# Graph kernel: dot attention, its layer norm and the edge messages in one block, with part of the gathers issued during dot

## What was changed

- The edges are sorted into 50 bins: first those whose source lies in the first 10 node tiles, by destination tile, then the others. The list takes 54 groups (864 tiles), of which the message stage uses at most 856.
- Dot attention, the layer norm after it and the message stage are one block. When the outputs of the first 10 tiles are done (after the second of five blocks of dot), VectorE normalizes these tiles between the tiles of the third block, and they are stored. GpSimd gathers the first 16 groups from them, and their rows are written to memory, to be read back in the message stage. The rest of the layer norm (15 tiles) and its store follow dot.
- In the message stage the groups are visited in a new order: two early ones, then in turn two that are gathered now and one early one, then the rest. The source lists of all groups are made during dot.
- The 11 scatter groups of dot go to the tables (5 groups in all) and to the layers (19 each). The scatter's lists are loaded group by group.
- In the attention layers the maxima of the next block end three runs ahead of it, not two, and are spread over all 12 runs.
- Dot's count tables have a ring of 2, not 3, and ScalarE's queue loads them; the message stage has rings of 3, not 4.

```diff
-FIRST_TILES = ()
+FIRST_TILES = (10,)
...
-TABLE_GROUPS = (0, 3)
-LAYER_GROUPS = ((3, 19), (19, 35), (35, 51))
-DOT_GROUPS = (51, 62)
+USED_TILES = -(-((ET * P + BINS * (P - 1)) // P) // 4) * 4
+EARLY_GROUPS = 16
+TABLE_GROUPS = (0, 5)
+LAYER_GROUPS = ((5, 24), (24, 43), (43, 62))
...
+                    step(nc.vector.tensor_scalar(need_f[:], tile_id[:], tile_end[:, NT - 1:NT], None, ALU.is_ge))
+                    nc.vector.tensor_scalar(need_i[:], need_f[:], 16.0, 16.0, ALU.mult, ALU.add).then_inc(column_made, 1)
...
-    slot = sb("slot", [P, count * G], i32)
-    ends = sb("ends", [P, count * G, 2])
+    LISTS = 4
+    slot = sb("slot", [P, LISTS, G], i32)
+    ends = sb("ends", [P, LISTS, G, 2])
...
-        pool.dma_start(slot[:], edges["slot"][:, first * G:last * G]).then_inc(tables_loaded, 16)
-        pool.dma_start(ends[:], edges["ends"][:, first * G:last * G, :]).then_inc(tables_loaded, 16)
...
+            g, k, m = first + i, i % STAGES, i % LISTS
+            pool.dma_start(slot[:, m, :], edges["slot"][:, g * G:(g + 1) * G]).then_inc(list_loaded[m], 16)
+            pool.dma_start(ends[:, m, :, :], edges["ends"][:, g * G:(g + 1) * G, :]).then_inc(list_loaded[m], 16)
...
-        MAX_RUNS = RUNS - AHEAD
+        EARLY = AHEAD + 1
...
+        max_begin = lambda j: max((j - 1) * RUNS - EARLY, 0)
+        max_stop = lambda j: j * RUNS - EARLY
+        max_block = lambda r: next((j for j in range(1, BLOCKS) if r < max_stop(j)), None)
+
+        def max_until(r):
+
+            j = max_block(r)
+            if j is None:
+                return max_end(BLOCKS - 1)
+            return max_first(j) + BLOCK_TILES[j] * MAX_PER * (r + 1 - max_begin(j)) // (max_stop(j) - max_begin(j))
...
-                    if run == MAX_RUNS - 1 and j + 1 < BLOCKS:
+                    if run == RUNS - EARLY - 1 and j + 1 < BLOCKS:
...
-def dot_attend(nc, a, x, ident, xT, hx, log_counts, y, edges):
+def dot_and_messages(nc, a, x, ident, xT, hx, log_counts, y, xtab, edges):
...
+        FIRST = FIRST_TILES[0]
+        FIRST_BLOCK = FIRST // BT - 1
...
+        norm_parts = (slice(0, FIRST), slice(FIRST, NT))
...
+        XG = 4
+        E_BUFS = W_BUFS
+        M_BUFS = 3
...
+        chunks_in = lambda g: (min((g + 1) * TB, USED_TILES) - g * TB) // CT
+        visits = [0, 1]
+        for e in range(2, EARLY_GROUPS):
+            visits += [EARLY_GROUPS + 2 * (e - 2), EARLY_GROUPS + 2 * (e - 2) + 1, e]
+        visits += range(EARLY_GROUPS + 2 * (EARLY_GROUPS - 2), SORTED_GROUPS)
...
+                for g in range(SORTED_GROUPS):
+                    if g >= ROWS:
+                        sp.wait_ge(src_made, g - ROWS + 1)
+                    sp.dma_start(row[:, g % ROWS, :, :].rearrange("p k w -> p (k w)"), sorted_groups[g]).then_inc(row_loaded[g % ROWS], 16)
+
+                sp.dma_start(xtab[FIRST * P:NP, :].rearrange("(t p) d -> p t d", p=P), x[:, FIRST:NT, :]).then_inc(filled, 16)
+                sp.wait_ge(xe_made, 1)
+                sp.wait_ge(filled, 16)
+                sp.dma_start(xtab[0:FIRST * P, :].rearrange("(t p) d -> p t d", p=P), y[:, 0:FIRST, :]).then_inc(x_stored, 16)
+                for g in range(EARLY_GROUPS):
+                    for c in range(NCH):
+                        sp.wait_ge(gathered[g % XG][c], 16 * CT * (g // XG + 1))
+                    sp.dma_start(edges["early"][g * P:(g + 1) * P, :], xg[:, g % XG, :, :].rearrange("p k d -> p (k d)")).then_inc(early_stored[g % XG], 16)
+
+                sp.wait_ge(src_made, SORTED_GROUPS)
+                for i, g in enumerate(visits):
+                    if i >= ROWS:
+                        sp.wait_ge(same_ready, visit_end[i - ROWS + 1])
+                        sp.wait_ge(feat_packed, i - ROWS + 1)
+                    sp.dma_start(row[:, i % ROWS, :, :].rearrange("p k w -> p (k w)"), sorted_groups[g]).then_inc(row_loaded[i % ROWS], 16)
+                    if g < EARLY_GROUPS:
+                        if g < E_BUFS:
+                            sp.wait_ge(prob_used, TILES)
+                        else:
+                            sp.wait_ge(raw_ready, visit_end[visit_of[g - E_BUFS] + 1])
+                        sp.wait_ge(early_stored[g % XG], 16 * (g // XG + 1))
+                        sp.dma_start(early_in[:, g % E_BUFS].rearrange("p k d -> p (k d)"), edges["early"][g * P:(g + 1) * P, :]).then_inc(early_loaded[g % E_BUFS], 16)
...
-                for _ in scatter(pool):
-                    pass
...
+                nc.gpsimd.iota(local_id[:], pattern=[[1, P]], base=0, channel_multiplier=0, allow_small_or_imprecise_dtypes=True).then_inc(id_made, 1)
+                for g in range(SORTED_GROUPS):
+                    pool.wait_ge(row_loaded[g % ROWS], 16 * (g // ROWS + 1))
+                    nc.gpsimd.tensor_copy(src[:, g, :], row[:, g % ROWS, :, ED + 1]).then_inc(src_made, 1)
+                pool.wait_ge(src_made, SORTED_GROUPS)
+                pool.wait_ge(need_loaded, 16)
+                for g in range(SORTED_GROUPS):
+                    h = g % XG
+                    if g < EARLY_GROUPS:
+                        held(pool, need_met, x_stored, pool.value_load(need[0:1, g * TB + TB - 1:(g + 1) * TB], min_val=16, max_val=32))
+                    elif g == EARLY_GROUPS:
+                        pool.wait_ge(x_stored, 32)
+                    before = g - XG
+                    if 0 <= before < EARLY_GROUPS:
+                        pool.wait_ge(early_stored[h], 16 * (before // XG + 1))
+                    for c in range(chunks_in(g)):
+                        if before >= EARLY_GROUPS:
+                            pool.wait_ge(raw_ready, visit_end[visit_of[before]] + c + 1)
+                        for t in range(c * CT, (c + 1) * CT):
+                            nc.gpsimd.indirect_dma_start(xg[:, h, t, :], None, xtab[:, :],
+                                                         bass.IndirectOffsetOnAxis(ap=src[:, g, t:t + 1], axis=0)).then_inc(gathered[h][c], 16)
...
+                    if t == (FIRST_BLOCK + 1) * NT + OUT_AFTER + 2:
+                        deviation(0)
                 keep_output(NB - 1)
+                deviation(1)
...
+                act.wait_ge(xe_made, 2)
+                act.wait_ge(x_stored, 16)
+                act.dma_start(xtab[FIRST * P:NP, :].rearrange("(t p) d -> p t d", p=P), y[:, FIRST:NT, :]).then_inc(x_stored, 16)
...
+                        if t // NT - 1 == FIRST_BLOCK:
+                            norm_begin(norm_parts[0])
+                    if t == (FIRST_BLOCK + 1) * NT + OUT_AFTER + 3:
+                        dve.wait_ge(be_loaded, 16)
+                        norm_end(0)
...
+                norm_begin(norm_parts[1])
+                norm_end(1)
...
+                    if g < EARLY_GROUPS:
+                        dve.wait_ge(early_loaded[g % E_BUFS], 16 * (g // E_BUFS + 1))
+                        rows_of = early_in[:, g % E_BUFS, lo:lo + CT, :]
+                    else:
+                        dve.wait_ge(gathered[g % XG][c], 16 * CT * (g // XG + 1))
+                        rows_of = xg[:, g % XG, lo:lo + CT, :]
```

More of the change, by code:

```diff
@@ L269, in _ @@
                 sp.dma_start(edges["slot"][:, :], block_i[:]).then_inc(stored, 16)
-                sp.wait_ge(stored, 48)
+                sp.wait_ge(stored, 64)
                 sp.wait_ge(rows_cleared, 16 * SORTED_GROUPS)
@@ L792, in steps @@
             nc.gpsimd.tensor_copy(stage[:, k, :, 0:ED], feat[:, k, :, :]).then_inc(staged, 1)
-            nc.gpsimd.tensor_copy(stage[:, k, :, ED:RW], ends[:, i * G:(i + 1) * G, :]).then_inc(staged, 1)
+            nc.gpsimd.tensor_copy(stage[:, k, :, ED:RW], ends[:, m, :, :]).then_inc(staged, 1)
             pool.wait_ge(staged, 2 * i + 2)
[L795 to L798, removed]
+            for t in range(G):
+                nc.gpsimd.indirect_dma_start(edges["sorted"][:, :], bass.IndirectOffsetOnAxis(ap=slot[:, m, t:t + 1], axis=0),
+                                             stage[:, k, t, :], None).then_inc(scattered[k], 16)
+                yield i * G + t
         for k in range(STAGES):
@@ L1061, in _ @@
                     ahead = runs[r + AHEAD][0] if r + AHEAD < len(runs) else None
-                    until = max_until(j + 1, run) if j + 1 < BLOCKS else next_max
+                    until = max_until(r)
                     if ahead is not None:
@@ L1454, in dot_attend @@
         sem = lambda n: nc.alloc_semaphore("dot" + n)
-        RING = 3
+        RING = 2
         S_BUFS = 3
@@ new lines, in dot_and_messages @@
+        visits += range(EARLY_GROUPS + 2 * (EARLY_GROUPS - 2), SORTED_GROUPS)
+        assert sorted(visits) == list(range(SORTED_GROUPS))
+        chunks = [(i, g, c) for i, g in enumerate(visits) for c in range(chunks_in(g))]
+        CHUNKS = len(chunks)
+        visit_of = {g: i for i, g in enumerate(visits)}
+        visit_end = [0]
+        for g in visits:
+            visit_end.append(visit_end[-1] + chunks_in(g))
```

(121 more changed lines are left out.)

236 lines of the change are left out of this document (58 added, 178 removed).

## The computation

```python
N_NODES, N_EDGES, D = 3125, 103125, 96
x = layernorm(x + L0(x))          # 3 attention layers over the edges
x = layernorm(x + L1(x))          # pooled neighbours, MLP, batch norm
# L2, dot attention: per edge and head
scores = clip(sum(q[rows] * k[cols]), -10, 10); e = exp(scores)
w = e / (segment_sum(e, rows)[rows] + 1e-8)
x = layernorm(x + (x + segment_sum(w * v[cols], rows)))
# L3, edge messages
msg = relu(x[src] + edge_attr @ We + be)
h = x + segment_sum(msg, dst)
h = relu(h @ W1 + b1) @ W2 + b2
x = layernorm(x + relu(batchnorm(h)))
```

## The kernel as it stood

| what | value |
|---|---|
| time, median of 3 (range) | 6321.39 us (6314.51 to 6321.99) |
| the profiled execution, its time | 6310.58 us |
| the profiled execution, its span | 6308.5 us |
| PE busy, weight loads busy | 3588.3 us (57%), 2168.0 us (34%) |
| DVE (VectorE) busy | 3895.3 us (62%) |
| ACT (ScalarE) busy | 2600.8 us (41%) |
| POOL (GpSimd) busy | 3922.7 us (62%) |
| mean granted TensorE clock | 0.742 of full speed |

### Profiler output for the unedited kernel

The page is one execution under the profiler, slowest core; times in us unless marked ns, Lnnn a source line. Parts: engine busy times, 40 slices in busy tenths (PEclk is TensorE's granted clock), DMA queues, the critical chain, the costliest instruction groups (busy, mean ns, idle before and its releaser), DMA issues. The chain is left out here.

```text
span 6308.5 us, 64541 instructions
## 1 busy us (share of the span) xinstructions
PE 3588.3 (57%) x23079; PEld 2168.0 (34%) x23080; DVE 3895.3 (62%) x4390; ACT 2600.8 (41%) x4127; POOL 3922.7 (62%) x3115
## 2 busy tenths in 40 slices
PE   2212221111254878867878678887678866666664
PEld 1112111111242444434444344444433324444442
DVE  2445453333479998789997799975589972222223
ACT  1000000000244778867778677783189951111111
POOL 1888888888814766637676366761087017777773
PEclk7555555555567989988999889998889976665655
DMA  8222222222696988658896588866232212222211
GB/s 277 18 20 18 18 17 8 0 0 0 180 342 168 211 205 206 131 146 201 205 212 140 139 199 206 206 153 196 89 113 88 74 49 54 54 54 54 52 50 26
DMA packets 402267, 722.19 MB, mean 114 GB/s; under 512 B 171741, under 2 KB 249483, under 8 KB 397854
## 3 DMA queue, kind: packets, MB, share of 16 engines
q0 software_dynamic: 231840, 286.03, 28.6%
q1 hardware_dynamic: 166894, 430.81, 19.9%
q10 hardware_dynamic: 3216, 1.23, 0.1%
HBM read 603.52 MB, written 114.31 MB: 114 GB/s over the span
## 5 line engine op out<-in xcount | busy, mean ns | idle before, releaser
L323 POOL DMA_INDIRECT counts<-plcell_add,plcell_slot x806 | 1257.6, 1560 | 383.1 <-issue 223.3
L1701 POOL DMA_INDIRECT emxg<-xtab,emsrc x832 | 788.6, 948 | 268.4 <-issue 252.9
L698 ACT ACT_TABLE_LOAD x1 | 1.3, 1283 | 1611.0 <-PE mtps L686 1611.0
L415 DVE TENSOR_REDUCE plnlow<-plsame 128x13 f32<-128x1664 bf16 x62 | 117.0, 1888 | 813.6 <-DMA counts<-plcell_add,plcell_slot 813.6
L1769 DVE TENSOR_TENSOR emmsg<-emps_m,emxg 128x384 f32<-128x384 f32 x208 | 115.9, 557 | 810.9 <-DMA emxg<-xtab,emsrc 800.0
L1818 PE MATMUL emps_a<-emmsg,emsame 128*128 128x96 f32 x1664 | 366.8, 391 | 404.2 <-DVE emsame L1756 396.5
L1818 PEld LDWEIGHTS emps_a<-emmsg,emsame 128*128 128x128 f32 x1664 | 321.4, 288 | 618.5 <-issue 618.5
L339 PE MATMUL plrows<-ident,plcell 128*128 128x128 f32 x806 | 174.0, 401 | 631.5 <-DVE plsame L409 630.8
L1195 PE MATMUL ga0psE<-ident,ga0logit 128*128 128x128 f32 x2500 | 397.8, 297 | 208.6 <-DMA ga0logit<-log_counts 128.4
L1195 PE MATMUL ga1psE<-ident,ga1logit 128*128 128x128 f32 x2500 | 398.4, 298 | 169.8 <-DMA ga1logit<-log_counts 97.9
L1195 PE MATMUL ga2psE<-ident,ga2logit 128*128 128x128 f32 x2500 | 398.5, 298 | 169.4 <-DMA ga2logit<-log_counts 95.2
(11 more groups left out here) (353 smaller groups left out, 9081.7 us busy)
## 6 DMA issues: line engine op xcount, KB each, us to landing
ga0logit<-log_counts POOLq DMA_DIRECT2D x88, 512.0 KB
ga1logit<-log_counts POOLq DMA_DIRECT2D x88, 512.0 KB
ga2logit<-log_counts POOLq DMA_DIRECT2D x88, 512.0 KB
counts<-plzeros SPq DMA_DIRECT2D x32, 1250.0 KB, 32.5
mthalf<-counts SPq DMA_DIRECT2D x50, 800.0 KB, 10.0
log_counts<-mtlogs SPq DMA_DIRECT2D x25, 1600.0 KB
ga0near<-log_counts SPq DMA_DIRECT2D x50, 800.0 KB, 5.0
ga1near<-log_counts SPq DMA_DIRECT2D x50, 800.0 KB, 4.7
```

The source lines that it names most:

```text
L323: nc.gpsimd.indirect_dma_start(counts[w][:, :], bass.IndirectOffsetOnAxis(ap=cell_slot[:, g % 2, j:j + 1], axis=0), cell_add[:, g % 2, j:j ...
L415: step(nc.vector.reduce_sum(nlow[:], same[:], axis=AX.X))
L698: nc.scalar.activation(logs[:, n % OUTS, q, :], ps[:, u % 3, 0:BW], ACT.Ln, bias=tiny[:, 0:1], scale=math.e).then_inc(log_made, 1)
L1701: nc.gpsimd.indirect_dma_start(xg[:, h, t, :], None, xtab[:, :], bass.IndirectOffsetOnAxis(ap=src[:, h, t:t + 1], axis=0)).then_inc(gather ...
```

## Forecast, written ahead of the run

GpSimd's gathers were taken to bound the kernel where the change acts. Message stage 175 us, filled waiting 40 us and layers 5 us off 6321 us gave about 6100 us; the forecast was 6105 us, range 6010 to 6190 us.

## On the chip

The edit saved 3.2% of the run time.

The changed kernel takes 6114.79 us (median of 8 runs, 6099.76 to 6122.71) against 6318.69 us before (8 runs): a ratio of 0.9676, with a 95% interval of 0.9664 to 0.9687. It is 204 us faster. The profiled execution took 6105.32 us, with a span of 6103.4 us and a mean granted clock of 0.762.

A forecast was written before the change was run, and what follows sets the result against it.

The forecast's parts named there:

- What bounds the message stage: Message stage: GpSimd bounds it with 832 gathers 1.25 us apart; about 691 remain after dot, 175 us gone.
- How many gathers fit: Second half of dot: some 315 us of room at 1.83 us per gather, so about 165 of 256 fit.
- 40 forecast: Between dot and message stage: early gathers fill GpSimd's waiting for layer norm and stored rows, estimated 40 us.
- The layers: Attention layers: earlier maxima and columns give 15 to 20 us back per layer, added scatters cost 15 us per layer.
- Dot even: Dot attention: it loses its scatters early and gains gathers late, so its time stays even.
- The strongest way to be slower: Layers lose over 70 us each to late masks and TensorE needs over 4 us per chunk: about 6340 us; slower 0.04.
- The faster case: Gathers beside dot run at the undisturbed 1.25 us, all 256 fit, and the kernel takes about 5990 us.

The follow-up runs named there:

- the kernel with the two-input clip: Changed kernel with VectorE's clip in dot, from tile 55 on, as an operation with two tensor inputs: 6101.65 us, ratio 0.9646.

## Afterwards

### Why the prediction was right

The kernel was forecast at 6105 us and took 6115 us. It was right in its sign and its main cause. That it came within 10 us is luck: two errors cancelled, 47 us too much for the message stage and 37 too little for the layers.

**What bounds the message stage.** The claim was that GpSimd's gathers set its end, and that what counts is how many are left when dot ends. This holds and is the main cause of the result: 144 gathers moved under dot, 712 were left instead of 832, and the stretch from dot's last tile to the last gather fell by 168 us (1086.9 to 918.9), of the 204 in all. With only 2 groups allowed under dot (32 gathers) the gain fell to about 77 us (ratio 0.9879; 6252 against 6331 us on the same chip), and that stretch was 1061 us: 142 of its 168 us are the other 112 early gathers, 26 the joined block with the first 32. With 9 groups, just as many as fitted anyway, it stayed where it was (ratio 0.9687 against 0.9676), though the message work began 120 us sooner.

**How many gathers fit.** I took the scatters' 1.83 us for a gather beside dot and 315 us of room, and expected 165 (the division gives 172). There were 288 us of room, and the gathers came 2.00 us apart, so 144 fitted. Those 21 more, at 1.29 us, are 27 us. After dot I took 1.25 us each; they came 1.29 us apart, about 28 us over 712. With 46 us of idle time from dot's last tile to the first gather filled (40 forecast), the stage gave 168 us and not 215.

**The layers.** I put the new schedule of the maxima at 15 to 20 us per layer and the added scatters at 15 us, so 5 us in all. The layers gained 42 us (32 to 42 us in five traces with this code). The mis-sized term is the schedule: alone in the kernel before it gave 94 us, or 28 to 34 us per layer. I had read ScalarE's wait for the columns, 40.5 us in most of the first layer, and taken less than half of it as gained. But most of it came back: 31 of 50 us in the second layer. ScalarE's wait for the columns was a wait of the others behind it too; TensorE's side of it, its wait for ScalarE, fell from 64 to 16 us there with the whole change. The scatters cost about 17 us per layer (42 instead of 93 us), near the 15 us forecast. Moved alone, with the old schedule, they cost only 6 us per layer: probably the waits for the columns had hidden them, since that wait shrank from 50 to 37 us in the second layer when the scatters came.

**Dot even.** 5 us less, which is within its variation (545 and 540 us in two traces with the same dot). In the kernel before with the scatters moved away it was 531 us. The gathers are not what takes these 9 us back: with only 32 of them beside dot it was 540 us as well. What does (the norm between its tiles, the source lists, the smaller ring of count tables, or the variation) is open.

**The strongest way to be slower** was masks late by over 70 us per layer and more than 4 us of TensorE per chunk of four tiles. The masks were late: the wait for them grew from 98 to 127 us in the second layer, but the scatters cost it some 17 us and not 70. The chunks came 3.6 us apart (770 us for 214), and TensorE still sat idle 242 us before them, nearly all of it waiting for VectorE. **The faster case**, gathers beside dot at 1.25 us, did not come: VectorE's operations held nearly all of them back, until 0.82 us or a little more behind the end of the operation that ran when a gather started.

### What to carry to other kernels

Where one engine's issue rate bounds a stage, count what can be issued earlier at the rate that it has there, not at the rate of the stage it leaves: here 2.0 us beside dot for 1.25 us in the open. A short wait per block that stops one engine after the other can be worth most of its length (here 28 to 34 us of about 50 per layer), and removing it seems to take away the slack in which other work was hidden: the same 39 scatters per layer cost 6 us with it and about 17 us without. Where a change has several parts, time them apart: here a small change of schedule was worth 94 us alone, and moved scatters gave about 51 of them back.

### What the runs showed of the hardware

A gather takes 0.95 us of GpSimd where VectorE does nothing in its way. Most VectorE operations seen here that run when it starts hold it until 0.82 us behind their own end. Those with two inputs in SBUF do, in dot (1.49 and 0.81 us; 154 of 156 gathers in the kernel with the two-input clip, the other two ran undelayed) and mostly the one-hots of the message stage (0.69 us; 22 of 27 gathers). In a kernel that leaves out the weighting in dot, where VectorE runs only fast one-input clips, those do too (1280 elements in 0.81 us, where two inputs take 1.49 us): 39 of 115 gathers ended so, and another 67 ended 0.11 or 0.12 us behind a later clip, which no gather did behind a two-input operation. The additions of the message stage, with one input in PSUM, hold nothing: 61 gathers started beside one between 5250 and 6010 us and took 0.95 us each.

This makes steps of the rate: with a tile of dot every 4.13 us exactly two gathers fit; with a busier VectorE and a tile every 5.13 us three fit (1.67 us apart), since they start when less of an operation is left, and that kernel was a little faster (ratio 0.9646 against 0.9676, intervals just apart) with 76 us more in dot. In the message stage, 27 of 187 gathers that start from 5500 to 5740 us do so while a one-hot runs, where it was 9 of 191 before. Over the whole stage (5250 to 6010 us) 96 of 590 do, and they are delayed by 23 us together: that is where 1.29 us instead of 1.25 come from.
